# Rotated moves ahead of a barrier, and filler products in the routed layer

### What is the reference?

```python
x = x + 0.5 * ffn(layernorm(x))
x = x + attn(layernorm(x))
x = x + 0.5 * ffn(layernorm(x))        # the same weights

# ffn: 16 experts of width 128, top 2 per token, and one shared expert of width 256
out = sum over experts e of combine[:, e] * ((silu(x @ Wu[e]) * (x @ Wg[e])) @ Wd[e])
out = out + (silu(x @ Su) * (x @ Sg)) @ Sd
# attn: 16 heads, causal
qg, kg = rope(x @ wq_geo), rope(x @ wk_geo)            # 128 wide per head
scores = g * (x @ wq_sem)(x @ wk_sem)^T / 8 + (1 - g) * qg kg^T / sqrt(128)
out = softmax(causal(scores)) @ (x @ wv) @ wo
```

### Which lines change?

The first half's two parts are both moved by SP before the barrier. For this ACT takes the first part's high copy ahead of a copy of S, and the second part's between the two projections of the other half; the first low part goes from POOL to DVE, the second stays on POOL. The other half's first high and low parts come ahead of the barrier too (ACT, POOL). After it, DVE does the first two tiles' masked minimum (`lows`) between the low parts of S, ahead of those of V. In `invert_slots` one filler product stands ahead of three of its four waits, and six stand between it and `project_down(0)`; both feed-forward blocks have these. The semaphores of the mask are joined into one, which is left out below.

```diff
--- before.py
+++ after.py
@@ -26,7 +26,7 @@
 NEXP = NSH + NE
 WCOLS = 2 * KD * F + D
 NB = 2 * N // P + NE - 1
-BUSY_HEAD, BUSY_STATS, BUSY_ROUTE, BUSY_TAIL, BUSY_HALF = 14, 3, 7, 5, 12
+BUSY_HEAD, BUSY_STATS, BUSY_ROUTE, BUSY_TAIL, BUSY_HALF, BUSY_HIDDEN = 14, 3, 7, 5, 12, 6
 W_GROUP, EARLY_GROUPS = 2, 3
 HOT = NB + 1
 SLOTS = 8
@@ -261,8 +261,8 @@
         self.gate_exp = a.sem("gate_exp")
         self.gate_step = a.sem("gate_step")
         self.gate_ready = a.sem("gate_ready")
-        self.mask_zero = a.sem("mask_zero")
-        self.mask_ready = a.sem("mask_ready")
+        self.mask_step = a.sem("mask_step")
+        self.geo_first_low = a.sem("geo_first_low")
         self.qk_loaded = a.sem("qk_loaded")
         self.v_loaded = a.sem("v_loaded")
         self.o_loaded = a.sem("o_loaded")
@@ -339,15 +339,20 @@
         act.wait_ge(self.rope_steps[r], 3 * (which + 1))
         act.activation(turned[:, 2 * which + 1, :].bitcast(F32R), turned[:, 2 * which, :], ACT.Copy).then_inc(self.geo_hi, 1)
 
+    def geo_low_signal(self, r, which):
+        if r == 0:
+            return (self.geo_los[0] if which else self.geo_first_low), 1
+        return self.geo_los[1], which + 1
+
     def geo_low(self, engine, r, which):
         turned, _, _ = self.buffers(r)
         engine.wait_ge(self.geo_hi, 2 * r + which + 1)
         engine.tensor_tensor(turned[:, 2 * which, :], turned[:, 2 * which, :], turned[:, 2 * which + 1, :], ALU.subtract)\
-              .then_inc(self.geo_los[r], 1)
+              .then_inc(self.geo_low_signal(r, which)[0], 1)
 
     def geo_move(self, sp, r, which):
         turned, _, _ = self.buffers(r)
-        sp.wait_ge(self.geo_los[r], which + 1)
+        sp.wait_ge(*self.geo_low_signal(r, which))
         move_blocks(sp, self.qk, turned, 0, r, which, self.geo_moved[r])
 
     def loads(self, sp):
...
@@ -584,7 +589,8 @@
                 sp.wait_ge(stored, 16 * NT)
             if start is not None:
                 start.next_loads(sp)
-                start.geo_move(sp, 0, 0)
+                for which in range(2):
+                    start.geo_move(sp, 0, which)
 
         @block.gpsimd
         def _(pool):
@@ -623,8 +629,8 @@
             if start is not None:
                 pool.wait_ge(x_updated, NT)
                 start.rope(pool, 0)
-                for which in range(2):
-                    start.geo_low(pool, 0, which)
+                start.geo_low(pool, 0, 1)
+                start.geo_low(pool, 1, 0)
 
         @block.scalar
         def _(act):
@@ -710,13 +716,14 @@
                 act.activation(start.warm[:], start.s_sem[:, 0:1], ACT.Exp)
                 for b in range(KD, 2 * KD):
                     start.norm.high(act, b)
+                start.geo_high(act, 0, 0)
                 start.sem_high(act, 1, 0, chunk_bank(("S", 1, 0)))
-                start.geo_high(act, 0, 0)
-                for which in range(2):
-                    start.geo_out(act, 1, which, chunk_bank(("X", 1, which)))
+                start.geo_out(act, 1, 0, chunk_bank(("X", 1, 0)))
                 start.geo_high(act, 0, 1)
+                start.geo_out(act, 1, 1, chunk_bank(("X", 1, 1)))
                 for is_k in range(2):
                     start.sem_high(act, is_k, 1, chunk_bank(("S", is_k, 1)))
+                start.geo_high(act, 1, 0)
 
         @block.vector
         def _(dve):
@@ -902,6 +909,7 @@
                 start.sem_low(dve, 0, 0, chunk_bank(("S", 0, 0)))
                 for b in range(KD, 2 * KD):
                     start.norm.low(dve, b)
+                start.geo_low(dve, 0, 0)
                 start.sem_low(dve, 1, 0, chunk_bank(("S", 1, 0)))
                 start.rope(dve, 1)
 
@@ -989,6 +997,8 @@
                 for k in range(TOPK):
                     for t in range(NT):
                         if t % 4 == 0:
+                            if k + t > 0:
+                                keep_busy(4, 1)
                             pe.wait_ge(hot_ready, 2 * k + t // 4 + 2)
                         last = pe.matmul(inverse, row_hot[:, k, t, :], block_token[:, k, t, :],
                                          start=(k == 0 and t == 0), stop=(k == 1 and t == NT - 1), skip_group_check=True)
@@ -999,6 +1009,7 @@
             up_gate(1)
             keep_busy(4, BUSY_ROUTE)
             invert_slots()
+            keep_busy(4, BUSY_HIDDEN)
             project_down(0)
 
             pe.wait_ge(w_at_ready, 1)
@@ -1354,8 +1365,8 @@
                     sp.wait_ge(geo_lo, 2 * (2 * (g - 1) + half) + which + 1)
                     move_blocks(sp, qk, rot, par, half, which, geo_moved[half])
 
-            for r, which in ((0, 1), (1, 0), (1, 1)):
-                start.geo_move(sp, r, which)
+            for which in range(2):
+                start.geo_move(sp, 1, which)
 
             def group(g, par, last):
                 if not last:
@@ -1390,8 +1401,7 @@
                     pool.tensor_tensor(rot[:, 2 * which, :], rot[:, 2 * which, :], rot[:, 2 * which + 1, :],
                                        ALU.subtract).then_inc(geo_lo, 1)
 
-            for which in range(2):
-                start.geo_low(pool, 1, which)
+            start.geo_low(pool, 1, 1)
             pool.sem_clear(ffn_sems)
             for part in (LO, HI):
                 for G in range(2):
@@ -1490,8 +1500,7 @@
                     act.wait_ge(m_ready, after)
                 act.activation(hi, raw, ACT.Copy).then_inc(done, 1)
 
-            for which in range(2):
-                start.geo_high(act, 1, which)
+            start.geo_high(act, 1, 1)
             for c in range(2):
                 act.wait_ge(m_ready, PRO_CHUNKS.index(("V", c)) + 1)
                 act.activation(v[:, HI, 2 * c:2 * c + 2, :].rearrange("p t n -> p (t n)"), start.places["V", c], ACT.Copy)\
@@ -1608,15 +1617,15 @@
                     own = (g - 1, 1 - par) if t[1] < 0 else (g, par)
                     project_add(m, bank, *own, (t[1] % 4) // 2, t[1] % 2, t[2])
 
-            for is_k in range(2):
-                start.sem_low(dve, is_k, 1, start.places["S", is_k, 1])
+            start.sem_low(dve, 0, 1, start.places["S", 0, 1])
+            lows((0, 0, 0))
+            start.sem_low(dve, 1, 1, start.places["S", 1, 1])
+            lows((0, 0, 1))
             for c in range(2):
                 dve.wait_ge(m_hi, PRO_READS.index(("V", c)) + 1)
                 dve.tensor_tensor(v[:, LO, 2 * c:2 * c + 2, :].rearrange("p t n -> p (t n)"), start.places["V", c],
                                   v[:, HI, 2 * c:2 * c + 2, :].rearrange("p t n -> p (t n)").bitcast(F32),
                                   ALU.subtract).then_inc(m_read, 1)
-            for i in range(2):
-                lows((0, 0, i))
             for i in range(2):
                 inverse((0, 0, i), 0)
 
```

More of the change, by code:

```diff
@@ L370, in mask_made @@
     def mask_made(self, pool):
-        pool.memset(self.mask[:], 0.0).then_inc(self.mask_zero, 1)
-        pool.wait_ge(self.mask_zero, 1)
+        pool.memset(self.mask[:], 0.0).then_inc(self.mask_step, 1)
+        pool.wait_ge(self.mask_step, 1)
         pool.affine_select(out=self.mask[:, N - P:N], in_=self.mask[:, N - P:N], compare_op=ALU.is_ge, fill=NEG,
-                           base=0, pattern=[[-1, P]], channel_multiplier=1).then_inc(self.mask_ready, 1)
+                           base=0, pattern=[[-1, P]], channel_multiplier=1).then_inc(self.mask_step, 1)
     def low_parts(self, pool):
```

### What does the profiler show before the change?

How to read it: one execution, slowest core, us unless ns; L and a number is a source line. 1 busy time by engine, 2 the same in 40 slices (tenths; PEclk the granted TensorE clock), 3 DMA queues, 4 the chain that set the end, 5 groups by cost and what they waited for, 6 DMA issues and landing times. The chain is left out here.

```text
span 726.6 us, 11775 instructions
## 1 busy us (share of the span) xinstructions
PE 657.1 (90%) x3868; PEld 562.0 (77%) x3868; DVE 480.9 (66%) x1289; ACT 395.0 (54%) x884; POOL 290.7 (40%) x259
## 2 busy tenths in 40 slices
PE   8899977599899999999989999999998997989990
PEld 5678855488798889879879888987987987677870
DVE  6734469666857757767785775776778777854444
ACT  4345424575756747656575674765657554344430
POOL 1265356464354324326435433432643000066325
PEclk9789999799999999999999999999999999999995
DMA  8946541521403213032030321303113000956634
GB/s 296 345 126 148 117 149 48 123 65 32 103 1 73 50 53 72 1 102 56 19 102 2 73 53 49 74 1 102 43 32 73 1 1 28 318 189 175 128 95 144
DMA packets 36747, 66.50 MB, mean 92 GB/s; under 512 B 5904, under 2 KB 17040, under 8 KB 36560
## 3 DMA queue, kind: packets, MB, share of 16 engines
q1 hardware_dynamic: 32176, 53.42, 25.1%
q0 software_dynamic: 4512, 12.33, 7.7%
HBM read 37.68 MB, written 11.27 MB: 67 GB/s over the span
## 5 line engine op out<-in xcount | busy, mean ns | idle before, releaser
L1429 ACT ACTIVATE at_probs<-at_S,at_low 128x128 f32<-128x128 f32 (+7 forms) x128 | 95.3, 745 | 45.6 <-DVE at_low L1557 45.4
L1568 DVE TENSOR_TENSOR at_pt<-at_TR,at_pt 128x512 fp32r<-128x512 f32 (+1 forms) x192 | 100.5, 551 | 23.0 <-ACT at_pt L1438 20.7
L1557 DVE CUSTOM_DVE_ANT_0 at_S<-at_S,st_mask 128x128 f32<-128x128 f32 (+7 forms) x128 | 96.3, 752 | 6.1 <-PE at_S L1668 5.9
L1438 ACT ACTIVATE at_pt<-at_TR 128x512 fp32r<-128x512 f32 (+1 forms) x192 | 87.0, 490 | 22.8 <-PE at_TR L1699 22.2
L1699 PE MATMUL at_TR<-all_consts,at_probs 128*128 128x128 f32 x576 | 84.5, 274 | 13.5 <-DVE at_pt L1568 12.3
L603 POOL DMA_INDIRECT f_rows<-xn_dram,f_sources x62 | 59.6, 962 | 74.0 <-DVE f_sources L818 44.1
L1699 PEld LDWEIGHTS at_TR<-all_consts,at_probs 128*128 128x128 f32 x576 | 66.6, 140 | 23.1 <-issue 17.0
L212 POOL TENSOR_TENSOR st_rot<-st_rot,st_cs 128x512 f32<-128x512 f32 x15 | 19.4, 1290 | 156.1 <-ACT st_x L1452 151.7
L1666 PE MATMUL at_S<-all_qk 128*128 128x512 f32 (+1 forms) x192 | 72.9, 379 | 8.6 <-DVE at_v L1615 8.4
L1390 POOL TENSOR_TENSOR st_rot<-st_rot 128x512 f32<-128x512 f32 x28 | 35.6, 1292 | 80.2 <-ACT st_rot L1471 80.2
L1667 PE MATMUL at_S<-all_qk 128*128 128x512 f32 (+1 forms) x192 | 67.3, 350 | 0.0
(11 more groups left out here) (223 smaller groups left out, 1733.0 us busy)
## 6 DMA issues: line engine op xcount, KB each, us to landing
all_qk<-st_rot SPq DMA_DIRECT2D x120, 128.0 KB, 2.4
un_w_routed<-in_w_ffn SPq DMA_DIRECT2D x16, 768.0 KB, 11.5
y_dram<-f_rows SPq DMA_DIRECT2D x30, 256.0 KB, 2.5
st_raw_qk<-in_w_qk SPq DMA_DIRECT2D x9, 512.0 KB, 3.6
st_raw_vo<-in_w_v SPq DMA_DIRECT2D x8, 256.0 KB, 2.9
st_raw_vo<-in_w_o SPq DMA_DIRECT2D x8, 256.0 KB, 2.9
f_w_raw<-in_w_ffn SPq DMA_DIRECT2D x4, 384.0 KB, 4.1
xn_dram<-f_rows SPq DMA_DIRECT2D x3, 512.0 KB, 8.0
```

The source lines that it names most:

```text
L1429: act.activation(probs_of(i, n), scores_of(i, n), ACT.Exp, bias=low[:, i % 4:i % 4 + 1], scale=-1.0, accum_out=total[:, i % 4:i % 4 + 1]). ...
L1438: act.activation(pt_cells(HI, i // QT, kt0, n, i % QT), TR[:, (BATCH[i] + c) % 2, 0:n, :], ACT.Copy)\
L1557: dve.tensor_tensor_reduce(scores_of(i, n), scores_of(i, n), mask[:, N - n:N], 1.0, 3.0e38, ALU.add, ALU.min, low[:, i % 4:i % 4 + 1]).the ...
L1568: dve.tensor_tensor(pt_cells(LO, i // QT, kt0, n, i % QT), TR[:, (BATCH[i] + c) % 2, 0:n, :], pt_cells(HI, i // QT, kt0, n, i % QT).bitcas ...
```

### What were the times without the change?

| | |
|---|---|
| time, median of 3 runs | 726.17 us (725.83 to 726.86) |
| the profiled execution's own time | 728.31 us |
| its span | 726.6 us |
| PE busy | 657.1 us (90%) |
| DVE / ACT / POOL busy | 480.9 / 395.0 / 290.7 us |
| granted PE clock, 22 to 31.8 us | 1.00 |
| granted PE clock, 31.8 to 42 us | 0.50 |
| granted PE clock, 640 to 642 us | 0.50 |
| granted PE clock, 135 to 144 us | 0.50 |
| last product of the first feed-forward block begins | 131.22 us |
| rotation of the second half on DVE ends | 134.6 us |
| first `keep_busy` product group, 7 products | 1.69 us |

### What happened to the run time?

Slower: a run takes 0.79% more time than it did.

The changed kernel takes 732.53 us (median of 5 runs, 730.60 to 733.65) where the kernel before takes 726.23 us: a ratio of 1.0079, 95% interval 1.0059 to 1.0098. It is slower by about 0.8%.

A forecast was written before the change was run, and what follows sets the result against it. The prediction took PE to bound the kernel almost everywhere, at a lowered clock in both places of the change. Its terms, 3.8 + 0.4 + 0.2 = 4.4 us less, gave 721.8 us, range 720.4 to 725.2.

The forecast's parts named there:

- the gain through the fillers: Both feed-forward blocks: fillers fill PE's idle time and keep the clock up; 3.8 us less in the first, 0.4 in the second.
- the early POOL low part may hold up DVE's rotation and the barrier by some tenths: Barrier before attention: a small delay, already counted within the 0.2 us gain there; third scores at about 141.0 instead of 141.43.
- The named way to the slower side: Clock falls anyway between the down products, fillers delay the sources, barrier comes later: about 728 us; chance of slower 0.06.
- the largest term: First feed-forward block: third block's up product at about 38.1 instead of 42.20 us, 4.1 us less, of which 3.8 counted.
- the six fillers fit into the idle time: Ahead of the first down product: six fillers cost about 1.45 us and fit PE's 1.58 us of idle time.
- the blocks start at 34.6: First feed-forward block: second down product from 33.15 us takes about 1.45 instead of 2.7 us, then the routed blocks start.
- The 0.4 us in the second feed-forward block: Clock is low there for only 3.5 us, partly hidden by the wait for the second low part: 0.4 us less.
- The barrier's other side: Behind the barrier: first half's moves stop being a wait, first scores near 136 instead of 140 us; 0.2 us less counted.

### Why was the prediction wrong?

The forecast was 721.8 us, 4.4 us less; the measured time is 732.53 us, 6.3 us more, outside the range of 720.4 to 725.2. Of the 10.7 us between them, 4.2 are the gain through the fillers that did not come; measured apart, the late barrier costs 0.50% (3.6 us) and the fillers 0.24% (1.8 us), and the rest lies within the intervals.

**The main cause of the loss: POOL's drain holds the barrier.** The change puts one more POOL operation ahead of the barrier between the first feed-forward block and attention, the first low part of the second half's rotation. It starts at 133.5 us, because it needs DVE's rotation and an ACT copy first. POOL's drain at this barrier ends 4.0 us behind the end of POOL's last operation: at 135.4 us before, at 139.1 us after, and the barrier opened 0.1 us later each time. DVE's drain was through at 134.0 us after, ACT's at 133.5, PE's at 131.6; they stood until 139.2, and the shift of 3.4 us is still there at the end of attention. This operation (with its ACT copy) moved ahead alone made the kernel before 0.50% slower (730.91 against 727.63 us); with it put back behind the barrier and everything else kept, the changed kernel took 727.84 us, even with before (ratio 1.0003, 0.9981 to 1.0024).

**The step that failed there.** The prediction said that "the early POOL low part may hold up DVE's rotation and the barrier by some tenths". It began with PE as the engine that sets the pace in both places of the change, and its rows gave the end of DVE's rotation (134.6 us) and the barrier (about 135.5 us), but no drain. Before, too, the opening was POOL's doing: DVE's drain was through at 134.6 us, POOL's at 135.4. The end of DVE's work stood near only by chance. The listing of the barrier's own instructions was in the trace of before, and shows a POOL drain of 5.26 us beside a DVE drain of 0.73. With it the sum was at hand: last POOL operation to end near 135, plus 4.0, is 139 us. The named way to the slower side did not have it either: it had the fillers delay the gather's sources, which they do not (in the second feed-forward block the first gather comes 20.84 us behind POOL's first operation with the fillers alone, 20.82 before).

One open end remains. With the same operation on DVE ahead of the barrier, POOL's drain ended at 135.3 us and no longer counted, the barrier opened at 136.8 us, 0.1 us behind DVE's drain, but the kernel took 730.29 us (ratio 1.0039), 1.8 us over the forecast of 728.5. So that POOL's drain held the barrier is shown, and moving the work to DVE saved less than it should have; why is not shown.

The Trainium skill, PSUM — Partial Sum Buffer, section "Engine vs sequencer instructions", says that a drain waits for its engine to go fully idle. The trace agrees: no drain of POOL ends before its last operation does. How long it takes beyond that, 4.0 us here, is measured in this case.

**The fillers: the largest term, 4.1 us at the start of the first feed-forward block's routed blocks, was wrong in its second half.** That the six fillers fit into the idle time and keep the clock up through the down products was right: idle time 1.58 to 0.26 us, clock 1.00 up to 36 us, and so in all five traces with fillers, while the three without have 0.50 to 0.54 from 31.8 to 34 us, in the second down product. That "the blocks start at 34.6" and then run 3.5 us at full clock to the third block's up product was wrong: they started at 35.26 us and took 5.7. PE had been late enough before to hide two other chains that end at about the same time: the gathered rows (PE waited until 35.26 and 36.44 us after) and ACT, which does two table loads and copies weights for attention before it copies the first rows (at 37.07 us before, 37.50 us with the fillers alone, 7.04 us behind the first gather in both). The time gained on PE turned into idle time, and the clock fell behind 36 us in the blocks instead of at 31.8 us in the down products. With the fillers alone the third block's up product came at 42.16 us, before at 42.20, forecast 38.1. From the first gather of rows to the first gather of results the block took 64.9 to 66.1 us in the five traces with fillers and 64.6 to 65.6 in the three without. The 0.4 us in the second feed-forward block did not come either: with the fillers alone ACT's copy came 5.45 us behind the first gather there, before 5.47.

**The fillers cost rather than gain.** Alone they made the kernel 0.24% slower (730.50 against 728.51 us, interval 0.08 to 0.41%). The whole change without them took 730.77 us (ratio 1.0050), with them 1.0079 and 1.0066, which agrees. Where the cost arises is open. The trace of the fillers alone puts it at a fall of the clock at 126 to 131 us, which delayed POOL's last operation and with it the drain by 2.4 us; but the change without fillers has such a fall too, and the whole change has none. The trace of the change without fillers points to the routed blocks instead: there the low clock fell on the down products, the blocks ran at full clock, and the third block's up product came 10.4 us behind the first gather, against 12.4 us in both traces of the whole change. So keeping the clock up through a stretch that did not count may have moved its fall into one that does; but with 12.1 and 12.2 us in the two other traces without fillers this is not shown.

**The barrier's other side was right.** All moves of the first half are issued by 132.75 us, and the first scores no longer wait for them; in the kernel after they start at 139.50 us, 0.3 us behind the barrier. The third scores come 5.3 us behind the barrier in all five traces with the new order, instead of 5.9 or 6.0 in the three with the old. The prediction counted 0.2 us for this, its own delay of the barrier included; the late barrier buried it. With the low part back behind the barrier the kernel was even with before although it has the fillers; whether the moves and masks earned their cost back is within the noise.

### What carries over to other kernels?

Before work is moved ahead of a barrier, look at each engine's drain, not at its last operation, and ask which drain ends last; an engine with a long drain should finish its part early. Here its late work was best left behind the barrier (727.84 us); on another engine ahead of it, it lengthened that engine's chain and saved only part (730.29 us, against 727.63 before). Before a stall on one engine is filled or sped up, look for what would end next: here rows from a DMA and an ACT chain stood within about 1 us of PE, and a clock held up to that point bought only idle time.

### What did the runs show of the hardware?

- POOL's drain took 4.0 us beyond its last operation at the barrier of the first feed-forward block, in all eight traces (for example 5.26 us for an operation of 1.29, 5.58 for 1.61, 5.24 for 1.27, 5.41 for 1.44). At the last barrier of the kernel it ended 3.9 us behind the last gather (725.5 against 721.6 us before). At the end of attention it took 1.39 us for an operation of 1.29 us: no such tail. The two blocks with the tail issue indirect DMAs from POOL, attention issues none; whether that is the cause was not tried.
- A two-operand DVE operation of 0.69 us took 1.63 us beside POOL's low part. The Trainium skill, GPSIMD Engine Reference, section "Specifications", says that POOL shares its SBUF interfaces with VectorE, with contention for DVE instructions with two SBUF inputs; the trace agrees, with 0.94 us for this one, and so does the kernel before, where one took 1.79 us.
- Behind 2.0 us of PE idle time in attention's preparation (its end at 125.73 us before) the granted clock fell to 0.50 within about 1 us in four of the eight traces (fillers alone, no fillers, low part back, low part on DVE) and stayed at 1.00 in the other four. What such a fall costs differs: from the first gather of results to the third scores the fillers alone took 48.2 us with it, before 45.8 without it; the change without fillers took 50.0 us with it, the whole change 49.8 and 50.2 without it. A forecast that a stretch will or won't keep the clock carries this as noise.
